# The last step of two layer norms: scale and shift, or subtract and multiply

**Trace summary.** One profiled execution on the slowest core, in us unless ns is written; L12 is line 12 of the kernel. 1 busy time (PEld: TensorE's weight loads), 2 busy tenths in 40 slices (PEclk: granted clock), 3 DMA queues, 4 the chain that ended last, 5 costly groups with the idle time before them and its releaser, 6 DMA issues.

```text
span 5295.3 us, 197343 instructions
## 1 busy us (share of the span) xinstructions
PE 4843.6 (91%) x73224; PEld 3669.2 (69%) x73224; DVE 3643.9 (69%) x7453; ACT 3405.9 (64%) x5387; POOL 2623.6 (50%) x3763
## 2 busy tenths in 40 slices
PE   3688888599999999999999999999999999999998
PEld 1455566477777777777777777777777777777776
DVE  2233333577777777777777777777777777777775
ACT  1233333377777777777777777777777777777776
POOL 6233333355555555555555555555555555555554
PEclk7899999799999999999999999999999999999999
DMA  2344443100000000000000000000000000000000
GB/s 63 103 130 129 133 130 117 34 26 25 26 26 26 26 26 26 26 25 25 26 26 25 25 26 26 26 26 25 25 25 26 26 26 26 26 26 26 26 25 22
DMA packets 304837, 219.26 MB, mean 41 GB/s; under 512 B 49206, under 2 KB 252008, under 8 KB 304680
## 3 DMA queue, kind: packets, MB, share of 16 engines
q1 hardware_dynamic: 304680, 216.83, 14.0%
HBM read 111.15 MB, written 111.94 MB: 42 GB/s over the span
## 4 chain that ended last, share of the span: by engine, by line
PE 70%; DVE 15%; issue 8%; ACT 3%; SPq 2%; DVEq 1%; POOL 1%; DMA 0%; ACTq 0%; POOLq 0%
PE bank L659 13%; PE bank L651 11%; PE bank L575 9%; DVE xn L1012 8%; PE bank L582 7%; PE bank L592 5%; PE bank L517 5%; PE bank L638 4%; PE bank L567 4%; DVE sc L987 4%; PE bank L530 4%; ACT shared L823 2%; PE bank L605 2%; PE bank L628 2%; PE bank L617 2%
## 5 line engine op out<-in xcount | busy, mean ns | idle before, releaser
L659 PE MATMUL bank<-fc_sb,g 128*98 128x128 f32 x8192 | 998.6, 275 | 1.5 <-ACT g L817 1.5
L659 PEld LDWEIGHTS bank<-fc_sb,g 128*98 128x98 f32 x8192 | 910.2, 165 | 19.8 <-ACT g L817 2.7
L651 PE MATMUL bank<-zt,fc_sb 128*128 128x392 f32 x2048 | 895.0, 519 | 3.0 <-ACT zt L810 2.3
L1153 POOL TENSOR_TENSOR res<-x,projb 98x512 f32<-98x512 f32 x256 | 325.4, 1271 | 1122.2 <-DVE x L1029 1122.2
L1012 DVE TENSOR_SCALAR xn<-x,lnp 98x128 f32<-98x128 f32 x1024 | 838.1, 879 | 4.0 <-POOL lnp L1082 4.0
L1171 POOL TENSOR_TENSOR sc<-sc,mx 128x784 f32<-128x784 f32 x512 | 775.5, 1517 | 11.2 <-DVE mx L993 3.3
L987 DVE TENSOR_TENSOR sc<-bank,shared 128x392 f32<-128x392 f32 x1024 | 528.8, 558 | 324.5 <-PE bank L592 324.4
L817 ACT ACTIVATE g<-bank,fc1b 128x392 f32<-128x392 f32 x1024 | 586.7, 587 | 247.8 <-PE bank L651 244.5
L605 PEld LDWEIGHTS bank<-ident_sb,sc 128*98 128x98 f32 x4096 | 465.2, 127 | 174.7 <-issue 98.1
L1082 POOL TENSOR_TENSOR lnp<-st 98x8 f32<-98x8 f32 x777 | 144.9, 214 | 847.9 <-DVE st L875 847.9
L971 DVE TENSOR_TENSOR shared<-bank,vmask_sb 98x512 f32<-98x512 f32 x512 | 354.0, 691 | 283.0 <-PE bank L575 283.0
(11 more groups left out here) (87 smaller groups left out, 7698.9 us busy)
## 6 DMA issues: line engine op xcount, KB each, us to landing
x<-x_scratch SPq DMA_DIRECT2D x768, 49.0 KB
out_x<-y SPq DMA_DIRECT2D x672, 49.0 KB
xc_even<-in_x SPq DMA_DIRECT2D x128, 196.0 KB
shared<-in_x SPq DMA_DIRECT2D x128, 196.0 KB
x_scratch<-xc_even SPq DMA_DIRECT2D x128, 196.0 KB
x_scratch<-shared SPq DMA_DIRECT2D x128, 196.0 KB
x<-x_scratch SPq DMA_DIRECT2D x256, 38.5 KB
out_x<-y SPq DMA_DIRECT2D x224, 38.5 KB
```

What stands on the lines that cost most here:

```text
L651: nc.tensor.matmul(ring[:, 0:ST], fc1[:, 128 * j:128 * j + 128], zt[:], start=True, stop=True).then_inc(full, 1)
L659: mm = nc.tensor.matmul(RC[0:PT, C * p:C * p + C], g[:, c, PT * p:PT * p + PT], fc2[:, c, :], start=c == 0, stop=c == HC - 1)
```

**Starting point.**

- time, median of 3: 5295.98 us (5291.1 to 5300.63)
- profiled execution, time: 5297.13 us
- its span: 5295.3 us
- granted PE clock, mean: 0.98 of full speed
- PE busy: 4843.6 us (91%)
- DVE busy: 3643.9 us (69%)
- ACT busy: 3405.9 us (64%)
- POOL busy: 2623.6 us (50%)
- share of the chain that ended last: PE / DVE: 70% / 15%
- of it the xn norm on DVE: 8%

**Computes.**

```python
def _ln(x, w, b):
    mu = x.mean(-1, keepdims=True)
    var = x.var(-1, keepdims=True)
    return (x - mu) / jnp.sqrt(var + 1e-05) * w + b
...
y = _ln(x, norm1_w, norm1_b)
# shifted windows of 7 x 7, 8 heads: qkv, softmax(q k + bias + mask) v, projection
x = shortcut + out
z = _ln(x, norm2_w, norm2_b)
z = gelu(z @ fc1_w.T + fc1_b) @ fc2_w.T + fc2_b
return x + z
```

**Patch.** The norm's last step was x * rstd + shift, with shift = -mean * rstd; two numbers per token as scalars. It is now (x + negm) * rstd, where negm = -mean is a scalar and rstd is a second tensor input, one number per token repeated along the channels. POOL no longer computes shift, and computes negm just ahead of rstd.

```diff
@@ -238,7 +238,7 @@
         A_JOBS = 3
         B_JOBS = (4, 5)
         SUMS, PROJECTION = 3, 4
-        SMALL = 6
+        SMALL = 5
         C_JOBS = 4
 
 
@@ -1009,8 +1009,8 @@
 
                 dve.wait_ge(small, SMALL * round_ + SMALL)
                 for p in range(PAIRS):
-                    ins = V.tensor_scalar(dst[:, p, :], src[:, p, :], lnp[:, 8, i, p:p + 1], lnp[:, 9, i, p:p + 1],
-                                          ALU.mult, ALU.add)
+                    ins = V.scalar_tensor_tensor(dst[:, p, :], src[:, p, :], lnp[:, 7, i, p:p + 1],
+                                                 lnp[:, 8, i, p:p + 1].to_broadcast([PT, C]), ALU.add, ALU.mult)
                 ins.then_inc(done, 1)
 
             def x1_norm(t):
@@ -1125,7 +1125,7 @@
 
                 ahead, t2, before = t.back(-1), t.back(2), SMALL * (t.n + 1)
                 _, mean_e, dev_e, _, mean_o, dev_o = [st[:, :, :, k] for k in range(6)]
-                sum_, dif, dev, dif2, dev_eps, dif4, var, negm, rstd, shift = [lnp[:, k] for k in range(10)]
+                sum_, dif, dev, dif2, dev_eps, dif4, var, negm, rstd = [lnp[:, k] for k in range(9)]
                 half_ = half[0:PT, 0:2 * PAIRS].rearrange("p (i k) -> p i k", i=2)
                 if ahead.there():
                     pool.wait_ge(stats[0], ahead.n + 1)
@@ -1136,8 +1136,7 @@
                 tt(dev, dev_e, dev_o, ALU.add).then_inc(small, 1)
                 pool.wait_ge(small, before + 1)
                 tt(dif2, dif, dif, ALU.mult)
-                P.tensor_scalar(dev_eps, dev, 1.0 / C, LN_EPS, ALU.mult, ALU.add)
-                tt(negm, sum_, half_, ALU.mult).then_inc(small, 1)
+                P.tensor_scalar(dev_eps, dev, 1.0 / C, LN_EPS, ALU.mult, ALU.add).then_inc(small, 1)
                 pool.wait_ge(small, before + 2)
                 tt(dif4, dif2, quarter[:], ALU.mult).then_inc(small, 1)
                 pool.wait_ge(small, before + 3)
@@ -1145,9 +1144,8 @@
                 pool.wait_ge(small, before + 4)
                 wait(pool, xn_sb, min(ahead.n, NS) if ahead.fixed else ahead.n)
                 wait(pool, z_sb, t2.n)
+                tt(negm, sum_, half_, ALU.mult)
                 tt(rstd, var, half_, ALU.pow).then_inc(small, 1)
-                pool.wait_ge(small, before + 5)
-                tt(shift, negm, rstd, ALU.mult).then_inc(small, 1)
 
             def add_bias(res, src, bias, done):
                 P.tensor_tensor(out=res, in0=src, in1=bias[:].unsqueeze(1).to_broadcast([PT, PAIRS, C]),
```

More of the change, by code:

```diff
@@ L216, in program @@
         st = sb("st", [PT, 2, PAIRS, 6])
-        lnp = sb("lnp", [PT, 10, 2, PAIRS])
+        lnp = sb("lnp", [PT, 9, 2, PAIRS])
         xt = sb("xt", [C, WINS, 2, N])
```

**After the run.** The edit cost 0.52% of the run time.

The kernel became slower: 5322.01 us (5316.71 to 5327.54, 6 runs) against 5294.7 us (5291.1 to 5300.63, 6 runs), a ratio of 1.0052 with a 95% interval of 1.0039 to 1.0065. The profiled execution has a span of 5325.7 us and a granted PE clock of 0.98, as before, so the clock has no part in it.

The account below looks back on a forecast made before the run. The prediction took TensorE to bound the strip loop, with DVE mattering only where TensorE waits for it. It added 11 us for later xn norms to 5296 us, giving 5307 us, range 5266 to 5326.

Parts of the forecast that it names:

- the sum: Whole kernel: 5296 us plus 11 us for later xn norms gives 5307 us; the added cost was put at 8 to 18 us.
- the new form is still held by GpSimd: First norm, xn: reading x and broadcast 1/std from SBUF, it still ends with GpSimd's residual plus what is left.
- The price of the form: xn norm: some 0.07 us more per 128-element instruction, two of four counting, so up to 0.14 us later.
- the last hold: xn norm beside GpSimd's residual: two of the four instructions were said to lie behind it, up to 0.14 us later.
- How many turns pay it: Strip loop: only the 129 strips whose transposes already waited for xn pay, less what is already hidden: 8 to 18 us.
- The first term: Strip loop: up to 0.14 us in the 129 waiting strips, less what is hidden, entered as 11 us.
- the step less on GpSimd: GpSimd's factor chain: about 0.2 us less, ending before the second maximum that the second subtraction awaits, so no gain.
- the second norm stays within its slack: Second norm of the strip loop: it grows by up to 0.3 us and costs the kernel nothing.
- The rival: xn norm runs freely beside GpSimd, ending two microseconds earlier; about half of 50.6 us gained, 5270 us; chance of faster 0.27.
- A reduction beside GpSimd is not stretched: Strip loop: a DVE reduction under GpSimd's first subtraction was said to run at its own speed; no size given.

**Why the prediction was right, and where a step missed.**

The kernel got slower, as forecast, from 5294.7 to 5322.01 us. The main cause is that the new vector instruction, with two tensor inputs in SBUF, is still held by GpSimd and takes 0.07 us more at each of two places: the first norm (xn) ends 0.14 us later, and TensorE's transposes of it now wait for it in every turn of the loop and not in every second. The mechanism was forecast; its size was not. The growth was 27 us where 11 had been forecast, which is also above the 8 to 18 us that the sum allowed. The time lies in the range only because the range ended at 5326 us, well above what the sum gave, and that part is luck.

- **That the new form is still held by GpSimd was right, and it is the main cause of the outcome.** The xn norm runs beside two GpSimd instructions. Four instructions of it took 3.27 us before and 3.41 us after. With the second input read from PSUM instead of SBUF (a constant 1.0 there, so that the multiplication by 1/std is left out), the same four ran in 1.11 us, and the kernel took 5269.37 us instead of 5322.01. With the DVE form alone changed, and GpSimd left as it was, the kernel took 5316.22 us against 5297.15: the form is what costs. The Trainium skill, "SBUF — State Buffer", section "Who interferes with whom", says that a DVE instruction with two SBUF inputs contends with a GpSimd instruction that reads SBUF, that one in a 2-port mode, which a `tensor_scalar` like the one before can enter, contends with GpSimd too, and that one with at most one SBUF input outside the 2-port modes does not. By these rules both kernels are held and the PSUM variant is not; the traces agree, with 3.27, 3.41 and 1.11 us, though no run here shows the mode of the form before.
- **The price of the form, up to 0.14 us for each xn norm, was right in size, its places only in part.** The prediction took 0.07 us an instruction from an addition of 392 elements in 558 ns; at that rate 128 elements take 0.18 us, and half of it is 0.09, which is what that row alone gives; 0.07 was measured. It laid both 0.07 us behind the last hold. The trace has one of them there. The other lies between the two GpSimd instructions: the second xn instruction now holds up GpSimd's residual, which grew from 1.27 to 1.34 us, and the third xn instruction ends only after that residual. The Trainium skill, "VectorE: DVE Perf Modes", section "Side-by-side: where the cycles go for N=2048 bf16", has two elements a cycle for a one-source instruction in SBUF and one for the regular mode. At its 0.96 GHz that would be, as an estimate, 0.067 us for 128 elements against 0.133. The 0.07 us more that was measured at each hold agrees.
- **How many turns pay it was mis-sized; this is the step that missed.** The prediction let only the 129 of 256 turns pay in which the transposes already waited for xn, and took something off for what is hidden. Nothing was hidden there: such a turn went from 16.75 us before to 16.90 after. And the other half of the turns had only 0.06 us to spare, so that xn's 0.14 us made them gated too, from 16.58 to 16.66 us. The first term is 0.15 x 128 = 19 us and not 11, and a second of 0.08 x 128 = 10 us was missing: 29 us by turns, 27.3 us measured.
- **That the step less on GpSimd brings nothing was right.** With that part alone the kernel took 5296.16 us against 5297.15, a ratio of 0.9998 (0.9989 to 1.0008). GpSimd's second subtraction then waits for the second maximum from DVE, as the prediction said: 0.24 to 0.32 us of new idle time on GpSimd.
- **That the second norm stays within its slack was right.** It grew from 1.10 to 1.13 us, by 0.03 us and not by the 0.3 us that had been allowed, since an instruction that is not held takes 0.34 us in either form. No new wait for it appears.
- **The rival, that the form runs freely beside GpSimd and gives 5270 us, did not happen, but its price was right.** With the hold gone, by the input from PSUM, the kernel took 5269.37 us. The price had been put at half of the 50.6 us of waits; the turns that waited became 0.17 us shorter (16.75 to 16.58 us), which is 22 us, and most of the rest lies in the first turns of the loop, where TensorE's matmuls waited 34.1 us for xn before and 23.6 without the hold. That half of the waits comes out so near to the sum of these two is partly luck.
- **A reduction beside GpSimd is not stretched: right, though the rows named for it show only GpSimd's second subtraction.** The reduction of 0.97 us runs under the first one, of 1.50 us, and the other reductions of its kind take 0.97 us as well.

**What to carry to other kernels.**

When a vector instruction is stretched by GpSimd, look at how many of its tensors lie in SBUF before changing the operation: here the step from one tensor input to two kept the hold and lengthened the part that is shared, so both engines lost (xn from 3.27 to 3.41 us, GpSimd's residual from 1.27 to 1.34). With the second input in PSUM the two-input instruction was out of the conflict, at 1.11 us (what it costs to bring the real factor there was not measured). And before pricing a delay by the waits that the profile already shows, measure the slack of the turns that do not wait: a slack smaller than the delay makes them pay too.

**What the runs showed that was not expected.**

- A free instruction of 98 x 128 takes 0.34 us in either form, and four in a row 1.10 or 1.13 us. What the new form costs more shows only where GpSimd is in the way: 0.14 to 0.15 us between the end of GpSimd's instruction and its own end, against 0.08 to 0.09.
- GpSimd is held for less than a whole DVE instruction. A DVE instruction of 0.34 us lengthened GpSimd's residual only from 1.27 to 1.34 us, and xn and GpSimd alternate: subtraction, one xn instruction, residual, one xn instruction.
- With xn out of the conflict, 2 us less of DVE time in each turn, the kernel gained only 0.55% on the kernel before: in the turns that had waited for xn, PE's own work was the limit 0.17 us further on, and in the others it was the limit already.
